# A recommendation tower on one core: attention's first loads issued in the encoders' program, and the measurement of the quarters moved

## The edit

The encoders' SBUF tensors are laid out in another order, so that `w_raw` lies over `blk_x` and `rows` over `blk_z`. The encoders' SyncE list ends with the loads of attention's first four weight pieces and first two row blocks, each behind the stores that empty its place. The encoders' program no longer waits for the last two stores (`last_stored`) at its end; attention waits for them where it first writes their places or reads their rows. The second part moves the measurement: the squares and sums of quarters 0 and 1 come earlier or one piece later, TensorE's calls are put in another order, and quarter 2 follows the last unit, ahead of quarter 3.

```diff
+            sp.wait_ge(low_stored[0], 64 * ENC)
+            for i in range(4):
+                sp.dma_start(first_w[:, i], w_qkv[0, :, i // 4, i % 4]).then_inc(w_ld[i], 16)
+            sp.wait_ge(low_stored[2], 32 * ENC)
+            for n in range(2):
+                sp.wait_ge(high_stored[n], 16 * (4 * ENC - 2))
+                sp.dma_start(first_rows[n], s_scr[n, 0, :, :, :, :, 0:P].rearrange("p x e k b -> p (x e k) b")
+                             ).then_inc(s_ld[n], 16)
...
-            for n in range(2):
-                act.wait_ge(high_stored[n], 16 * 4 * ENC)
+            act.wait_ge(high_stored[0], 16 * 4 * ENC)
             act.wait_ge(low_stored[0], 64 * ENC)
-            act.wait_ge(low_stored[1], 32 * ENC)
             act.wait_ge(low_stored[2], 32 * ENC)
...
-    SPLIT_AT, NEGATE_AT = 33, 37
-    OUT_TURNS = [(0, 0, 40), (0, 1, 41), (0, 2, 43), (0, 3, 44), (1, 0, 46), (1, 1, 48), (1, 2, 49), (1, 3, 50),
-                 (2, 0, 54), (2, 1, 55), (2, 2, 57), (2, 3, 58)]
-    AMP_TURNS = [(0, 45), (1, 51), (2, 60)]
+    SPLIT_AT, NEGATE_AT = 33, 35
+    OUT_TURNS = [(0, 0, 39), (0, 1, 40), (0, 2, 41), (0, 3, 43), (1, 0, 45), (1, 1, 46), (1, 2, 47), (1, 3, 49)]
+    AMP_TURNS = [(0, 45), (1, 51)]
...
-            for i in range(RAW):
-                sp.dma_start(w_raw[:, i], w_qkv[0, :, i // KB, i % KB]).then_inc(w_ld[i], 16)
-            for i in range(STEPS):
+            for i in range(2, STEPS):
...
+                if n == 0 and U < 2:
+
+                    act.wait_ge(last_stored[U], LAST_STORES[U])
...
-            for m in range(KB):
-                out_squares(QUARTERS - 1, m)
-            amplitudes(QUARTERS - 1)
+            for q in range(2, QUARTERS):
+                for m in range(KB):
+                    out_squares(q, m)
+                amplitudes(q)
...
                 for q, m, at in OUT_TURNS:
-                    if at == i:
+                    if at + 1 == i:
                         out_sums(q, m)
...
             sup_turn(3)
-            sup_turn(4)
             measure(0, 0)
             measure(0, 1)
             measure(0, 2)
+            sup_turn(4)
             measure(0, 3)
-            measure(1, 0)
+            for m in range(KB):
+                measure(1, m)
             sup_turn(5)
-            for m in range(1, KB):
-                measure(1, m)
-            measure(2, 0)
-            measure(2, 1)
             sup_turn(6)
-            measure(2, 2)
-            measure(2, 3)
             sup_turn(7)
-            for m in range(KB):
-                measure(3, m)
+            for q in range(2, QUARTERS):
+                for m in range(KB):
+                    measure(q, m)
```

More of the change, by code:

```diff
@@ L38, with encoders @@
 LEFT, TOPS, RIGHT = 0, 1, 2
-def encoders(nc, x_st, w_enc, w_top1x, b1, g1, be1, b2, bt1, identity, ids, tables, strength, s_scr, h1x_scr):
+def encoders(nc, x_st, w_enc, w_top1x, b1, g1, be1, b2, bt1, identity, ids, tables, strength, s_scr, h1x_scr, w_qkv, first_w,
+             first_rows, w_ld, s_ld, last_stored):
     HALVES, XC, _, KB, HB = x_st.shape
@@ L168, in sem @@
             return ctx.enter_context(nc.semaphore(name))
+        a_high = sb("enc_a_high", [P, ARING, KB, N512], F32R)
+        w_high = sb("enc_w_high", [P, RING, KB, N512], F32R)
+        blk_z = sb("enc_block_z", [P, 2 * BT, N512], F32)
+        w_low = sb("enc_w_low", [P, RING, KB, N512], F32R)
+        a_temp = sb("enc_a_temp", [P, KB, N512], F32)
+        blk_x = sb("enc_block_x", [P, 2 * BT, N512], F32)
         raw = sb("enc_raw", [P, RING, 2, KB, N512], F32)
-        w_high = sb("enc_w_high", [P, RING, KB, N512], F32R)
-        w_low = sb("enc_w_low", [P, RING, KB, N512], F32R)
-        a_high = sb("enc_a_high", [P, ARING, KB, N512], F32R)
+        blk_y = sb("enc_block_y", [P, 2 * BT, N512], F32)
         a_low = sb("enc_a_low", [P, ARING, KB, N512], F32R)
-        a_temp = sb("enc_a_temp", [P, KB, N512], F32)
         h_rows = sb("enc_h_rows", [P, HALVES * BT, D], F32)
-        blk_x = sb("enc_block_x", [P, 2 * BT, N512], F32)
-        blk_y = sb("enc_block_y", [P, 2 * BT, N512], F32)
-        blk_z = sb("enc_block_z", [P, 2 * BT, N512], F32)
         ident = sb("enc_ident", [P, P], F32)
@@ L240, in encoders @@
         split_low = sem("enc_split_low")
-        high_stored = [sem(f"enc_high_stored_{n}") for n in range(2)]
-        low_stored = {blk: sem(f"enc_low_stored_{name}") for blk, name in ((0, "x"), (1, "y"), (2, "z"))}
+        high_stored = [sem("enc_high_stored_0"), last_stored[0]]
+        low_stored = {0: sem("enc_low_stored_x"), 1: last_stored[1], 2: sem("enc_low_stored_z")}
         low_sem = {(0, 1): low_stored[0], (1, 0): low_stored[0], (1, 1): low_stored[1], (0, 0): low_stored[2]}
@@ L673, in attend_and_project @@
 def attend_and_project(nc, s_scr, w_qkv, b_qk, w_out, wo_high, wo_low, rows, spare, b_v, b_o, w_int, identity, o_scr, a_scr,
-                       ws_scr, z_scr, strength, len_sq, w_meas, wm_scr, sup_scr, top_weights, top_consts, b_post, h1x_scr):
+                       ws_scr, z_scr, strength, len_sq, w_meas, wm_scr, sup_scr, top_weights, top_consts, b_post, h1x_scr,
+                       w_raw, w_ld, s_ld, last_stored):
     MODS, HALVES = s_scr.shape[:2]
@@ L711, in attend_and_project @@
     QUARTERS = TILES * P // QUARTER
-    SPLIT_AT, NEGATE_AT = 33, 37
-    OUT_TURNS = [(0, 0, 40), (0, 1, 41), (0, 2, 43), (0, 3, 44), (1, 0, 46), (1, 1, 48), (1, 2, 49), (1, 3, 50),
-                 (2, 0, 54), (2, 1, 55), (2, 2, 57), (2, 3, 58)]
-    AMP_TURNS = [(0, 45), (1, 51), (2, 60)]
+    SPLIT_AT, NEGATE_AT = 33, 35
+    OUT_TURNS = [(0, 0, 39), (0, 1, 40), (0, 2, 41), (0, 3, 43), (1, 0, 45), (1, 1, 46), (1, 2, 47), (1, 3, 49)]
+    AMP_TURNS = [(0, 45), (1, 51)]
     LATE_SLOTS = 5
+    LAST_STORES = 16 * ENC * 4, 16 * ENC * 2
     z_tiles = z_scr.rearrange("h t p n e f -> (h t) p n e f")
@@ L757, in attend_and_project @@
         wv_low = over(8, "att_wv_low", [P, ENC, KB, HD], F32R)
-        w_raw = over(16, "att_w_raw", [P, RAW, COLS], F32)
         bias = over(28, "att_bias", [P, QK], F32R)
@@ L871, in sup_banks @@
             return banks[:, 0:2] if t < 2 else banks[:, 6:8]
-        w_ld = [sem(f"att_w_loaded_{i}") for i in range(RAW)]
         consts_ld = sem("att_consts_loaded")
-        s_ld = [sem(f"att_s_loaded_{i}") for i in range(2)]
         w_high_done = sem("att_w_high_done")
@@ L971, in _ @@
                 at += src.shape[1]
-            for i in range(RAW):
-                sp.dma_start(w_raw[:, i], w_qkv[0, :, i // KB, i % KB]).then_inc(w_ld[i], 16)
-            for i in range(STEPS):
+            for i in range(2, STEPS):
                 U, n = divmod(i, MODS)
                 T = U % TILES
-                if i >= 2:
-                    hold(projected, (i - 1) * PARTS)
+                hold(projected, (i - 1) * PARTS)
+                if U == BT and n == MODS - 1:
+                    for done, count in zip(last_stored, LAST_STORES):
+                        sp.wait_ge(done, count)
                 sp.dma_start(s_cols[:, n % 2].bitcast(F32).rearrange("p x e k b -> p (x e k) b"),
@@ L1428, in measured @@
             def measured(i):
+                for q, at in AMP_TURNS:
+                    if at == i:
+                        amplitudes(q)
                 for q, m, at in OUT_TURNS:
@@ L1431, in measured @@
                         out_squares(q, m)
-                for q, at in AMP_TURNS:
-                    if at == i:
-                        amplitudes(q)
             def top_split():
@@ L2041, in _ @@
             top_split()
-            for m in range(KB):
-                out_sums(QUARTERS - 1, m)
-            amplitudes_low(QUARTERS - 1)
+            for q in range(2, QUARTERS):
+                for m in range(KB):
+                    out_sums(q, m)
+                amplitudes_low(q)
         @block.tensor
@@ L2483, in dlrm_tower @@
             nc.semaphore("y_stored") as y_stored:
-        encoders(nc, x_st, w_enc, w_top1x, b1, g1, be1, b2, bt1, identity, ids, (tbl_0, tbl_1, tbl_2, tbl_3),
-                 strength, s_scr, h1x_scr)
         with ExitStack() as ctx:
@@ L2489, in dlrm_tower @@
                 pass
-            w_high = ctx.enter_context(nc.sbuf_tensor("w_high", [P, ENC, KB, N512], F32R))
-            w_low = ctx.enter_context(nc.sbuf_tensor("w_low", [P, ENC, KB, N512], F32R))
-            rows = ctx.enter_context(nc.sbuf_tensor("rows", [P, BT * ENC * N512], F32))
+            with nc.sbuf_tensor("w_high", [P, ENC, KB, N512], F32R) as w_high, \
+                    nc.sbuf_tensor("w_low", [P, ENC, KB, N512], F32R) as w_low, \
+                    nc.sbuf_tensor("rows", [P, BT * ENC * N512], F32) as rows, \
+                    nc.sbuf_tensor("att_below_w_raw", [P, 2 * ENC * KB * 256], F32), \
+                    nc.sbuf_tensor("att_w_raw", [P, 4, w_qkv.shape[4]], F32) as w_raw:
+                pass
+            w_ld = [ctx.enter_context(nc.semaphore(f"att_w_loaded_{i}")) for i in range(4)]
```

(9 more changed lines are left out.)

## The program it belongs to

```python
def enc(W1, b1, g, be, W2, b2):                       # two encoders, real and imaginary
    h = gelu(_ln(x @ W1.T + b1, g, be), approximate=False)
    return (h @ W2.T + b2).reshape(Bsz, N, D)         # Bsz 1024, N 4, D 512
sr, si = enc(er_...), enc(ei_...)
qr, qi, kr, ki, vr, vi = heads(sr @ Wq_r.T + bq_r), ...   # 8 heads of 64
ar = einsum(qr, kr) + einsum(qi, ki);  ai = einsum(qi, kr) - einsum(qr, ki)
w = softmax(sqrt(ar ** 2 + ai ** 2 + 1e-08) * HD ** (-0.5))
attn_r, attn_i = (w @ vr) @ Wo_r.T + bo_r, (w @ vi) @ Wo_i.T + bo_i
R = attn_r @ int_Wr - attn_i @ int_Wi;  I = attn_r @ int_Wi + attn_i @ int_Wr
f = cos(phase between the N modalities) * strength
sup_r, sup_i = sum_j f R_j, sum_j f I_j               # the superposition, then normalised
mr = sup_r @ meas_Mr.T - sup_i @ meas_Mi.T            # the measurement
mi = sup_r @ meas_Mi.T + sup_i @ meas_Mr.T
amp = sqrt(mr ** 2 + mi ** 2)
z = gelu(_ln(amp @ post_W.T + post_b, post_g, post_be), approximate=False)
h = relu(concat([z, x]) @ W_top1 + b_top1);  h = relu(h @ W_top2 + b_top2);  y = h @ W_top3
```

## Where the time went without the edit

| what | value |
|---|---|
| time, median of 3 runs | 2796.88 us (2796.8 to 2798.55) |
| the profiled execution | 2798.06 us, span 2796.3 us |
| TensorE busy | 2560.7 us, 92% |
| VectorE busy | 2154.0 us, 77% |
| ScalarE busy | 1398.5 us, 50% |
| GpSimd busy | 512.8 us, 18% |
| moved by DMA | 531.66 MB, mean 190 GB/s |

### One profiled run, no edit

The page is one execution under the profiler, slowest core; times in us unless marked ns, Lnnn a source line. Parts: engine busy times, 40 slices in busy tenths (PEclk is TensorE's granted clock), DMA queues, the critical chain, the costliest instruction groups (busy, mean ns, idle before and its releaser), DMA issues. The chain is left out here.

```text
span 2796.3 us, 31972 instructions
## 1 busy us (share of the span) xinstructions
PE 2560.7 (92%) x12456; PEld 2159.8 (77%) x12456; DVE 2154.0 (77%) x2114; ACT 1398.5 (50%) x2298; POOL 512.8 (18%) x260
## 2 busy tenths in 40 slices
PE   8999999999999999999599999998899788964568
PEld 6888888888888888888488878887688666854566
DVE  5786775778787774878268989999867799978855
ACT  3222446433322346333237777777854576546631
POOL 6000000000000000000117777777523000000000
PEclk9999999999999999999899999999899989986779
DMA  8676653466877643466545665555666456643100
GB/s 296 220 270 234 226 186 121 177 234 251 331 285 252 231 180 128 178 232 246 184 122 174 180 193 145 150 154 151 216 228 250 160 180 226 232 160 121 68 35 0
DMA packets 293833, 531.66 MB, mean 190 GB/s; under 512 B 15450, under 2 KB 191770, under 8 KB 284723
## 3 DMA queue, kind: packets, MB, share of 16 engines
q1 hardware_dynamic: 248754, 450.25, 46.9%
q10 hardware_dynamic: 43712, 79.18, 8.0%
q0 software_dynamic: 1216, 0.20, 0.1%
HBM read 431.00 MB, written 104.86 MB: 192 GB/s over the span
## 5 line engine op out<-in xcount | busy, mean ns | idle before, releaser
L323 ACT CAST enc_w_high<-enc_raw 128x1024 fp32r<-128x1024 f32 x238 | 249.9, 1050 | 742.4 <-PE enc_banks L24 706.7
L474 DVE TENSOR_TENSOR enc_w_low<-enc_raw,enc_w_high 128x1024 fp32r<-128x1024 f32 x238 | 290.9, 1222 | 280.4 <-ACT enc_w_high L323 279.9
L22 PE MATMUL enc_banks<-enc_a_high,enc_w_high 128*128 128x512 f32 x1008 | 393.1, 390 | 0.0
L24 PE MATMUL enc_banks<-enc_a_high,enc_w_low 128*128 128x512 f32 x1008 | 392.3, 389 | 0.0
L23 PE MATMUL enc_banks<-enc_a_low,enc_w_high 128*128 128x512 f32 x1008 | 392.1, 389 | 0.0
L22 PE MATMUL enc_banks<-enc_w_high,enc_a_high 128*128 128x512 f32 x896 | 351.0, 392 | 16.0 <-DVE enc_w_low L474 11.3
L23 PE MATMUL enc_banks<-enc_w_low,enc_a_high 128*128 128x512 f32 x896 | 350.3, 391 | 0.0
L24 PE MATMUL enc_banks<-enc_w_high,enc_a_low 128*128 128x512 f32 x896 | 350.0, 391 | 0.0
L1225 ACT ACTIVATE att_pv<-att_v,att_wts 128x128 f32<-128x128 f32 x976 | 292.8, 399 | 0.9 <-POOL att_wv_low L1603 0.9
L1603 POOL TENSOR_TENSOR att_wv_low<-att_w_raw,att_wv_high 128x256 fp32r<-128x256 f32 x16 | 18.2, 1152 | 1313.8 <-ACT att_wv_high L1174 1313.7
L1704 DVE TENSOR_TENSOR att_prod<-att_qk 128x3072 f32<-128x3072 f32 x64 | 235.8, 3684 | 2.9 <-POOL att_qk L1618 1.4
(11 more groups left out here) (276 smaller groups left out, 5599.3 us busy)
## 6 DMA issues: line engine op xcount, KB each, us to landing
enc_raw<-w_enc SPq DMA_DIRECT2D x384, 512.0 KB, 4.2
rows<-s_scratch SPq DMA_DIRECT2D x64, 1024.0 KB, 6.0
enc_block_z<-x_st SPq DMA_DIRECT2D x63, 512.0 KB, 5.7
enc_block_x<-x_st SPq DMA_DIRECT2D x33, 512.0 KB, 5.7
s_scratch<-enc_h_rows ACTq DMA_DIRECT2D x16, 1024.0 KB, 4.2
o_scratch<-att_pv ACTq DMA_DIRECT2D x64, 256.0 KB, 3.9
rows<-o_scratch SPq DMA_DIRECT2D x16, 1024.0 KB, 5.8
pos_z<-z_scratch SPq DMA_DIRECT2D x16, 1024.0 KB, 6.2
```

Source lines behind the costliest of these rows:

```text
L22: pe.matmul(out, w_high, x_high, start=first, stop=False)
L24: return pe.matmul(out, w_low, x_high, start=False, stop=last)
L323: nc.scalar.copy(w_high[:, s % RING], raw[:, s % RING, 0]).then_inc(w_high_done, 1)
L474: nc.vector.tensor_tensor(w_low[:, s % RING], raw[:, s % RING, 0], w_high[:, s % RING].bitcast(F32), ALU.subtract).then_inc(w_low_done, 1)
```

## On the chip

The kernel now needs 0.54% less time.

The changed kernel takes 2783.23 us (median of 5 runs, 2781.23 to 2785.1) against 2798.55 us of the kernel before, timed beside it: ratio 0.9946, 95% interval 0.9932 to 0.9961, so about 15 us less. The profiled execution took 2785.1 us, its span is 2783.3 us, 13.0 less than the 2796.3 of before.

What follows compares the result with a forecast made beforehand. The prediction took attention behind the hand-over as a fixed chain and the end as bound by VectorE and in-order ScalarE waits. Its terms, -8.5 - 15 + 21.5 = -2 us, gave near 2795; it predicted 2794 us, between 2783 and 2805.

Steps and rivals of the forecast that it cites:

- The hand-over: Between encoders and attention: the weight ring's first refill moves up about 8 us, credited as -8.5 us.
- The program's start: Attention's program, with early loads in SBUF and the last landing not awaited, starts some 4 us earlier.
- The superposition: Near the kernel's end: new places of the squares and the third quarter's leaving save -15 us in all.
- a few more: Unsized remainder of the -15 us, expected from units before, beside about -8 for waits and -4 for third-quarter work.
- The rival: Superposition: VectorE alone sets the pace, waits were hidden, only 6 us return; 2804 us; slower by over 0.2%: chance 0.27.
- The third quarter behind the last unit: At the end: four pieces of 5.76 us, 23 us, partly offset by an earlier start, counted as +21.5 us.
- The lower clock: Behind the last unit: TensorE may come to the third quarter at its lower clock; allowed for within +21.5 us.

## Afterwards

### Why the prediction was right in direction and too small

The main cause of the outcome is the hand-over from the encoders to attention: with it alone the kernel took 2785.51 us where the kernel before took 2796.67, and that is 11 of the 15 us (13.0 between the two profiled executions). The new measurement alone brings 2.3 us (2794.35), because two large amounts nearly cancel: the superposition becomes 24.6 us shorter and the stretch behind it 21.0 us longer.

- *The hand-over was put at -8.5 us, because the ring's first refill would go out some 8 us earlier.* The mechanism held, the size was 10.2: the last wait of the stretch, for the eighth weight piece, ends just that much earlier. The refill went out 8.0 us earlier, but 1.5 of them are the encoders' own scatter, so 6.5 count. What was left out is that each refill also lands faster once the row blocks no longer move beside it: 3.9 us instead of 5.6, which is most of the other 3.8. With only the rows put back behind the constants a refill took 5.2 us and the hand-over 3.2 us more. The Trainium skill, page "DMA: Bandwidth & Descriptors", section "Issuing engines are not separate DMA queues", says that transfers started by different engines run on the same 16 DMA engines and interleave; by that rule, refills of ScalarE's queue are slowed by row loads of SyncE's, and these medians agree.
- *The program's start was estimated 4 us earlier, as the last landing is not awaited.* It came 4.1 us earlier, but with the landing awaited again only 1.9 us were lost at the first step on queries and keys: with the early start SyncE came to the load of the awaited constants 1.7 us later, counted from the program's start.
- *The superposition was put at -15 us: 8 for waits taken away, 4 for the third quarter's work, a few more.* This is the step that failed, by its size: 24.6. One wait of ScalarE (7.15 us) and one long unit (30.0 us against 22.4) were read as the amount. The waits of VectorE, the engine that sets the pace there, sum to 21.8 us for squares alone, 15.8 of them for the first two quarters (where the forecast had 8 and a few more) and 6.0 for the third; with 2.9 us of the third quarter's own work that makes 8.9 where the forecast had 4. All of it went. With the first two quarters at their old places VectorE waited 13.8 us again and the superposition took 14.0 us longer.
- *The rival was that the waits were hidden under VectorE's own pace and only 6 us would come back.* It falls: VectorE stood in those waits itself. It works its list in order and the sum that needs a square stands ahead of the unit's next step. The Trainium skill, page "PSUM — Partial Sum Buffer", section "Engine vs sequencer instructions", says that the queues of ScalarE, VectorE and GpSimd are strict FIFO; the trace agrees, with VectorE idle up to 6.7 us ahead of one sum of 0.43 us (2560.1 to 2566.8) while what its next step reads had been ready since 2558.3. (The rival's 2804 us is the sum with +21.5; with the 23 us that it names it comes to 2805.)
- *The third quarter behind the last unit was put at +21.5 us.* It measured +21.0: 23.0 for four more parts, less 1.9 because TensorE starts sooner behind the last unit. The lower clock that the forecast allowed for was no extra cost, as the kernel before pays it too, ahead of its last quarter. But the move was no price that the rest needed: with the third quarter alone put back at its old places, and the first two at the new ones, the kernel took 2771.58 us, 11.7 less than the changed kernel. There the superposition grew by only 8.1 us and the end shrank by 19.8.

The sum of the prediction was -2 us with 2794 as its likeliest time; the trace gives -13.0 and the median is 2783.23. That is only 0.2 us above the lower end of the stated range, 2783 to 2805, so that the range held the time by luck as much as by its sum. Nearly all of the difference is the superposition's term, 9.6 us too small.

### What to carry to other kernels

To price a wait that an in-order engine causes, sum the waits of the engine that sets the pace over the whole stretch; one long wait seen on its neighbour is only a sample. Where two programs meet, fetch what the second needs first under the tail of the first, the bulk with the small: late bulk makes the small refills land later too (5.2 us instead of 3.9). And when a change bundles a move that saves with one that costs, take them apart: here the third quarter's move alone cost 11.7 us.

### What the runs showed of the hardware

TensorE came to the measurement behind the last unit at the lower of its two clocks, in both kernels. Windows of the kernel after: us, busy us of each engine with the number of instructions, granted clock, DMA share, GB/s.

```profile
2612.00:2656.00 44.00, 3.23 (x14) 2.83 (x15) 38.44 (x48) 19.34 (x22) 0.00 (x0) 0.50 0.05 14
```

```profile
2657.90:2663.64 5.74, 5.74 (x45) 5.74 (x45) 4.64 (x4) 3.98 (x3) 0.00 (x0) 0.89 0.52 211
2663.64:2703.96 40.32, 40.28 (x336) 40.08 (x334) 5.32 (x10) 7.49 (x10) 0.00 (x0) 1.00 0.00 1
```

Timeline of TensorE in the same kernel, the third quarter's first matmul and the first at the pace that then stays:

```profile
2656.36 0.56 PE L22 MATMUL att_banks<-pos_late_cols,pos_wi_high 128*128 128x256 f32 x1
...
2659.26 0.27 PE L23 MATMUL att_banks<-pos_late_cols,pos_wi_high 128*128 128x256 f32 x1
```

And in the kernel before, the fourth quarter:

```profile
2692.50 0.55 PE L22 MATMUL att_banks<-rows,pos_wi_high 128*128 128x256 f32 x1 [1.49 <-DVE rows L1869]
...
2695.82 0.28 PE L22 MATMUL att_banks<-rows,pos_wi_high 128*128 128x256 f32 x1
```

In the 44 us ahead of the third quarter TensorE was busy for 3.23 us, and the granted clock was 0.50, which is 1.2 GHz. The first 13 matmuls then took 2.90 us; from 2659.26 on one follows the other every 0.12 us, which is 1.6 us for 13, and from 2663.64 the clock is 1.00, 2.4 GHz. So the slow start cost 1.3 us. In the kernel before, the first 15 took 3.32 us where 1.8 would do, 1.5 us: the change adds no slow start. The Trainium skill, page "TensorE: Matmul & The Clock Gate", Part 1, gives the same two states, 1.2 GHz idle and 2.4 GHz busy; the trace agrees with 0.50 and 1.00.
